# Gathered key and value rows: the weighting moved from VectorE to ScalarE

**Profile.** One profiled execution on the slowest core, in us unless ns is written; L12 is line 12 of the kernel. 1 busy time (PEld: TensorE's weight loads), 2 busy tenths in 40 slices (PEclk: granted clock), 3 DMA queues, 4 the chain that ended last, 5 costly groups with the idle time before them and its releaser, 6 DMA issues.

```text
span 6145.8 us, 70076 instructions
## 1 busy us (share of the span) xinstructions
PE 3792.5 (62%) x21449; PEld 2758.9 (45%) x21449; DVE 4309.5 (70%) x13162; ACT 1754.5 (29%) x3955; POOL 4529.1 (74%) x4207
## 2 busy tenths in 40 slices
PE   2434545466676778887544445555666678788766
PEld 2333333344454556665333333343444555556544
DVE  2676776677776878787446766776777678788673
ACT  1011211222333334443220112222222334344433
POOL 1677777777777777777617777777777777777774
PEclk7666767688888999998766667677888889999987
DMA  6111111111111111111101111111111111111111
GB/s 131 39 46 47 47 48 48 46 48 49 47 44 49 48 49 50 47 49 49 46 6 47 48 48 46 48 44 50 48 50 48 44 48 48 49 49 49 48 49 34
DMA packets 218445, 295.95 MB, mean 48 GB/s; under 512 B 151248, under 2 KB 151376, under 8 KB 218064
## 3 DMA queue, kind: packets, MB, share of 16 engines
q0 software_dynamic: 134144, 270.82, 17.4%
q10 hardware_dynamic: 65568, 16.78, 1.2%
q1 hardware_dynamic: 18352, 3.77, 0.4%
HBM read 290.05 MB, written 17.83 MB: 50 GB/s over the span
## 4 chain that ended last, share of the span: by engine, by line
POOL 28%; issue 9%; DVE 8%; PE 4%; ACT 1%; DMA 0%; POOLq 0%; ACTq 0%; DVEq 0%; SPq 0%
POOL G L452 27%; DVE kv L862 1%; PE bank L670 1%; DVE G L861 1%; PE bank L644 1%; PE bank L657 1%; DVE masked L928 1%; PE bank L719 1%; DVE si L911 1%; DVE sv L908 0%; DVE fcode L993 0%; DVE work L991 0%; DVE mx L886 0%; DVE work L914 0%; PE bank L676 0%
## 5 line engine op out<-in xcount | busy, mean ns | idle before, releaser
L452 POOL DMA_INDIRECT G<-kv_table,row_u x4096 | 4426.8, 1081 | 1399.7 <-issue 1244.6
L657 PE MATMUL bank<-ident,probs 128*128 128x128 f32 x4352 | 832.8, 313 | 1652.1 <-ACT probs L505 1092.3
L657 PEld LDWEIGHTS bank<-ident,probs 128*128 128x128 f32 x4352 | 547.5, 159 | 2114.0 <-ACT probs L505 2084.2
L505 ACT ACTIVATE probs<-bank,nmax 128x512 f32<-128x512 f32 (+3 forms) x1280 | 803.6, 628 | 2020.4 <-DVE nmax L889 1292.8
L861 DVE TENSOR_TENSOR G<-G,weight 128x2048 f32<-128x2048 f32 x256 | 585.9, 2289 | 727.8 <-DMA G<-kv_table,row_u 725.4
L477 ACT COPY probsT<-bank 128x512 f32<-128x512 f32 (+3 forms) x1280 | 668.6, 522 | 1001.9 <-PE bank L657 1000.4
L862 DVE TENSOR_REDUCE kv<-G 128x128 f32<-128x2048 f32 x256 | 930.2, 3634 | 8.8
L886 DVE TENSOR_REDUCE mx<-bank 128x1 f32<-128x512 f32 (+3 forms) x1152 | 661.9, 615 | 290.4 <-PE bank L644 210.5
L644 PE MATMUL bank<-k2T,q 128*128 128x512 f32 (+3 forms) x1280 | 720.0, 662 | 57.2 <-ACT k2T L521 57.2
L644 PE MATMUL bank<-x1T,q 128*128 128x512 f32 (+3 forms) x1280 | 630.2, 588 | 126.7 <-ACT q L568 126.7
L670 PE MATMUL bank<-probsT,v 128*65 128x128 f32 x4352 | 614.7, 290 | 5.4 <-DVE obuf L875 5.4
(11 more groups left out here) (156 smaller groups left out, 3180.1 us busy)
## 6 DMA issues: line engine op xcount, KB each, us to landing
G<-kv_table,row_u POOLq DMA_INDIRECT x4096
kv_table<-in_L_ffn_keys_table ACTq DMA_DIRECT2D x1, 8192.0 KB, 32.7
kv_table<-in_L_ffn_values_table ACTq DMA_DIRECT2D x1, 8192.0 KB, 63.0
rules<-in_L_tok_rule_transform SPq DMA_DIRECT2D x2, 800.0 KB, 9.8
out_rows<-obuf SPq DMA_DIRECT2D x32, 32.0 KB
e_a<-in_L_tok_a_n,ids POOLq DMA_INDIRECT x32, 2.5
e_b<-in_L_tok_b_n,ids POOLq DMA_INDIRECT x32, 2.5
rule_i<-in_L_tok_token_rules,ids POOLq DMA_INDIRECT x32, 2.4
```

The source lines that it names most:

```text
L452: pool.indirect_dma_start(G[:, n % SLOTS, r, :], None, kv_table, bass.IndirectOffsetOnAxis(ap=row_u[:, t % RING, c:c + 1], axis=0),).then_ ...
L505: nc.scalar.activation(probs[:, g % 4, 0:widths[c]], SB[g % 4][:, 0:widths[c]], ACT.Exp, bias=nmax[:, h:h + 1]).then_inc(s_exp, 1)
L657: last = nc.tensor.transpose(TB[:, j * P:(j + 1) * P], probs[:, g % 4, j * P:(j + 1) * P], ident[:])
```

**Old kernel.**

| what | before |
| --- | --- |
| time, median of three runs | 6143.8 us |
| the profiled execution, its span | 6145.8 us |
| GpSimd busy | 4529.1 us (74%) |
| VectorE busy | 4309.5 us (70%) |
| of it multiplying by the weights, 256 instructions | 585.9 us, 2289 ns each |
| of it adding up over the rows, 256 instructions | 930.2 us, 3634 ns each |
| TensorE matmul busy | 3792.5 us (62%) |
| ScalarE busy | 1754.5 us (29%) |
| last row gather starts at | 6091.0 us |

**Reference program.**

```python
kv_scores, indices = _pk(x, Wq_pk, pk_keys)          # softmax over the 16 best, and their rows
ind = indices + offsets[None, None, :, None]
k = jnp.einsum('bnhk,bnhkd->bnhd', kv_scores, keys_table[ind])
v = jnp.einsum('bnhk,bnhkd->bnhd', kv_scores, values_table[ind])
sim = jnp.einsum('bihd,bjhd->bhij', q, k)
sim = jnp.where(causal, sim, neg)
attn = jax.nn.softmax(sim, axis=-1)
out = jnp.einsum('bhij,bjhd->bhid', attn, v)
```

**Modification.** ScalarE multiplies each of the 16 gathered rows of a head by its weight, in place, in 16 instructions of 128x128 numbers. It does so just ahead of the exponentials of the attention head beside which VectorE has the sum. It waits for the head's gathers and, by a new semaphore, for the tile's normalized weights. VectorE no longer waits for the gathers but for ScalarE's last product, and keeps the reduction alone.

```diff
 # ScalarE, attention(att, t), ahead of a head's first exponential
                                 if c == 0:
                                     beside(att, t, h)
+                                    scale_at("front" if att == 1 else "back", t, h)
                                     act.wait_ge(s_max, n0 + h + 1)
...
+                    def scale_at(stage, tile, place):
+                        for t, h in heads_at.get((stage, tile, place), ()):
+                            n = t * H + h
+                            slot = n % SLOTS
+                            act.wait_ge(s_weight, t + 1)
+                            act.wait_ge(s_g[slot], 256 * (n // SLOTS + 1))
+                            for r in range(TOPK):
+                                last = nc.scalar.mul(G[:, slot, r, :], G[:, slot, r, :], weight[:, t % RING, h, r:r + 1])
+                            last.then_inc(s_scaled, 1)
...
 # VectorE, combine_at
-                            dve.wait_ge(s_g[slot], 256 * (n // SLOTS + 1))
-                            w = weight[:, t % RING, h, :].unsqueeze(2).to_broadcast([P, TOPK, 2 * D])
                             rows = G[:, slot, :, :]
-                            link(V.tensor_tensor(rows, rows, w, ALU.mult))
+                            dve.wait_ge(s_scaled, n + 1)
                             last = V.tensor_reduce(kv[:, h, :], rows.rearrange("p r f -> p f r"), AX, ALU.add)
                             last.then_inc(s_comb, 1)
...
 # VectorE, choice_step, step 7
-                            link(V.tensor_tensor(w, w, wsum[:].unsqueeze(2).to_broadcast([P, H, TOPK]), ALU.mult))
+                            V.tensor_tensor(w, w, wsum[:].unsqueeze(2).to_broadcast([P, H, TOPK]), ALU.mult).then_inc(s_weight, 1)
```

More of the change, by code:

```diff
@@ L272, in lm_block @@
         s_g = [sem(f"gathered{n}") for n in range(SLOTS)]
-        s_comb = sem("head_combined")
+        s_comb = sem("head_combined"); s_scaled = sem("rows_scaled"); s_weight = sem("weights_normalized")
         s_ks = sem("k_rows_copied"); s_kT = sem("k_transposed"); s_kTs = sem("kT_in_sbuf"); s_vs = sem("v_in_sbuf")
```

**After the run.** The edit cost 1.5% of the run time.

The kernel got slower: 6239.7 us (median of four runs, 6239.1 to 6241.2) against 6147.5 us (6143.6 to 6152.65) in the same comparison, a ratio of 1.0149 (95% interval 1.0135 to 1.0163).

What follows compares the result with a forecast made beforehand. The prediction took GpSimd, with its gathers, to bound the kernel. From 6144 us it took off 280 for gathers no longer held up and added 30 for ScalarE's products and the end: 5894 us, predicted as 5895, between 5835 and 6020.

Steps and rivals of the forecast that it cites:

- GpSimd bounds the kernel, and VectorE's product holds it up: Gathers and the time before them fill 5826.5 of 6145.8 us; 256 two-input products hold GpSimd up some 280 us.
- The 16 products of a head cost ScalarE 3.1 us: On ScalarE, ahead of a head's exponentials: copies of that size start 0.19 us apart, so about 3.1 us a head.
- Of the 790 us that the products were to take, 30 us come through to the time: ScalarE's added products, 790 us in all, hide in early tiles; 30 us for what comes through late, and the end.
- GpSimd can run five heads ahead, about 100 us, before a late attention reaches it: In tiles with three or four chunks a head, GpSimd's lead of five heads, about 100 us, cushions TensorE's delay.
- The strongest way to the other side: ScalarE, held at the gathers, makes attention the late half's bound; half of 790 us gives 6259 us; chance of slower 0.13.

**Why the prediction was wrong.**

The main cause: ScalarE's 16 products for a head are one block of 4.77 us ahead of that head's exponentials, and in the later tiles, where attention needs nearly as long as the gathers, the block leaves TensorE without work, and what VectorE does behind it comes late. With no products anywhere the kernel took 5749 us (one run); with the 16 products of a head as one block, 6240 us; with the same 16 products cut into pieces between the exponentials of the head before, 5881 us. So the block cost 491 us and the removal of VectorE's product had given 397 us. It was the uncut block, and not VectorE's wait for it: with the 16 products as one block inside the head before, VectorE waited for products for 29.1 us in all instead of 761.2, and the kernel took 6377 us.

Point by point:

- GpSimd bounds the kernel, and VectorE's product holds it up: right. With all products left out the gathers were 383 us less busy with unchanged idle time, and the time fell by 397 us. The term was put at 280 us, from one gather that was held for 1.09 us, and was too small. 397 / 256 is 1.55 us for each product, and over all 256 products in the trace of the kernel before, what the gathers beside one took beyond 0.94 us each comes to 1.53 us on average. The one example was milder than most: its gather began 1.08 us into the product, close to its middle. Another product of the kernel before was met 0.78 us in, and held its gather for 2.33 - 0.94 = 1.39 us (timeline):

```profile
5898.35 2.29 DVE L861 TENSOR_TENSOR G<-G,weight 128x2048 f32<-128x2048 f32 x1
...
5899.13 2.33 POOL L452 DMA_INDIRECT G<-kv_table,row_u  x1 [0.30 <-issue]
```

The Trainium skill, SBUF — State Buffer, section Who interferes with whom, says that a VectorE instruction with two SBUF inputs contends with a GpSimd instruction that reads SBUF, and that a reduction on trn2 never does. The trace agrees on both: 2.33 us beside the product, 0.94 us beside the reduction.

- The 16 products of a head cost ScalarE 3.1 us: too low; it was 4.77 us: the products start 0.29 us apart, and the last one shows 0.39 us. The 0.19 us came from two plain copies. The products are of another form, a multiplication by a column of weights. The kernel before had activations of the same size with a column as operand (here it is added, and the input is in PSUM), and they start 0.26 us apart (timeline), which would have given some 4.2 us:

```profile
2486.96 0.37 ACT L537 ACTIVATE base<-bank,projb 128x128 f32<-128x128 f32 x1 [2.20 <-PE bank L712]
2487.22 0.36 ACT L538 ACTIVATE rule_row<-bank,half 128x128 f32<-128x128 f32 x1
```

The Trainium skill, Perfetto Trace Analysis, section Optimizing Scalar/DVE Operations, says that each ScalarE instruction on SBUF has a data-access overhead of about 93 ns, that a profiled latency holds about twice this overhead, since half of it overlaps with the next instruction, and that larger operations can help. The trace agrees: one product shows 391 ns and the next starts after 293 ns, 98 ns less. VectorE did the work of 16 of them in 2.29 us.

- Of the 790 us that the products were to take, 30 us come through to the time, since the gathers set the pace in the early tiles, and in the late ones the 2.3 us that VectorE drops and GpSimd's slack take up most of it: this is the step that failed. It was 6240 - 5749 = 491 us. I set the price against ScalarE's idle share (29% busy) and its 1292.8 us of waiting for maxima. But idle time on a page is a sum over the span; what counts is whether ScalarE is idle at the place where the block stands, and in the later tiles it wasn't: the head's maxima were there, and beside the block looked at the exponential started 4.4 us after them. Counted from the maxima or from the block's start, whichever was later, it started on average 2.1 us later in the 36 blocks of the first 1000 us, and 4.3 us later in the 40 blocks from 1500 to 2500 us. With eight of the 16 products (a block of 2.44 us) 149 us came through, with all 16 the 491 us. For a block of 3.1 us the two points give, as an estimate, 149 + 342 x (3.1 - 2.44) / (4.77 - 2.44) = 246 us, and a time near 5995 us. With the share of 40% that came through of the 16 products (491 of 1221 us, 256 x 4.77) it would be near 5749 + 0.4 x 790 = 6065 us. Both are below the time before. The length alone doesn't explain the miss either: 30 of 790 us is a share of 4%, and 4% of the 1221 us is some 46 us. What was wrong above all is the share, and for the kernel to come out slower it took both.

- GpSimd can run five heads ahead, about 100 us, before a late attention reaches it: too hopeful. GpSimd waited 499.5 us for chosen rows (154.8 us before) and 141.2 us for slots (0.3 us before). The slots are one tie; the other is that VectorE chooses the next rows beside attention heads, so that a late attention also makes the row numbers late. The prediction didn't have that tie.

- TensorE's clock wasn't in it either. Its same matmuls were busy for 3730.5 us without products, 3819.1 us with the products cut up, and 3958.1 us with the blocks. Around one block the granted clock was 1.00 before it, 0.94 beside it, and 0.50 in the 5.8 us behind it. The Trainium skill, TensorE: Matmul & The Clock Gate, section What's actually happening, says that the array's clock is throttled by default and that activity releases it; the rows agree with that. How much of the 491 us is clock and how much is the hole itself wasn't measured apart.

- The strongest way to the other side was: ScalarE, held at the gathers ahead of a head's exponentials, makes attention the bound in the late half, and with half of its price coming through the time is 6259 us. Attention as the bound in the late half is what happened, and it was given too small a chance. The reason was another: ScalarE's idle time ahead of its products is 0.0 us, so the gathers didn't hold it; the length of the block did. That 6259 lies so close to 6240 is in part luck: the price was larger (1221 instead of 790 us), the share smaller (40%), and the gain larger (397 instead of 280 us), and these nearly cancel.

**What to carry to other kernels.**

Price moved work at the place in the receiving engine's program where it will stand: look at the timeline for what that engine, and those behind it, do there, above all in the tiles where the second bound lies close under the first. The same work in pieces, put where the engine waits within its chain, turned a loss of 1.5% into a gain of 4.3% here. Take the duration from rows of the same form of instruction, and a stall's size from its total, not from one instance.

**What the runs showed of the hardware.**

- A two-input product of VectorE on SBUF (128x2048, 2.29 us) delayed GpSimd's indirect gathers by 1.53 us in all, on average; taking 256 of them away gave 397 us. The 500 gathers that ran wholly inside VectorE's reduction took 0.94 us each.

The Trainium skill, SBUF — State Buffer, section SBUF: two separate sides, box The "DVE blocks DMA" trap, tells of such a hold for VectorE in a 2-port performance mode, and section Who interferes with whom infers that descriptor writing isn't stopped by a product. The gathers here, which read their row numbers from SBUF, were held; which part of a gather waits, no run here shows.

- ScalarE's products on the same buffers held nothing up that the mean shows: with them cut up the gathers' mean was 982 ns, with no products at all 987 ns.
- ScalarE products of 128x128 by a column of weights start 293 ns apart and show as 391 ns each; two plain copies of that size started 190 ns apart and showed as 290 and 300 ns.
